# The last sixteen steps of a segment softmax: one running sum in a PSUM bank, or one sum per step added by VectorE

## The edit

In the last two batches (`TAIL` is step 816) PE starts a fresh sum in one of the three `q_edge` banks, which the finished products no longer need. DVE computes `acc[block] = acc[block] * keep + bank` for each step, and at the first step of each of the two batches scales the block's sums in `acc` by `factor` first. ACT hands the running sum over once, at step 815, and then neither copies nor scales. In the prepare phase four semaphores now count the writes of the seven `kv` slots in pairs, instead of seven.

```diff
-        kv_out = [core.sem(f"p_kv_out{j}") for j in range(SB)]
+        kv_out = [core.sem(f"p_kv_out{j}") for j in range((SB + 1) // 2)]
...
-                        dve.wait_ge(kv_out[n % SB], 16 * (n // SB))
+                        dve.wait_ge(kv_out[n % SB // 2], (16 if n % SB == SB - 1 else 32) * (n // SB))
...
+        kept, handed, tail_done = core.sem("a_kept"), core.sem("a_handed"), core.sem("a_tail")
+        TAIL = STEPS * (BATCHES - 2)
...
-                    if n != 1 or not has(B, n, -LAG - 1):
+                    if n != 1 or not has(B, n, -LAG - 1) or B >= BATCHES:
                         return
...
+                def add_sum(n, B):
+
+                    r = STEPS * B + n - LAG - 2
+                    if not TAIL <= r < STEPS * BATCHES:
+                        return
+                    blk = dve.value_load(core.block_of[0:1, r:r + 1], min_val=0, max_val=BLOCKS - 1)
+                    own_sum = core.acc[:, bass.ds(blk * W, W)]
+                    dve.wait_ge(mm_done, r + 1)
+                    if r == TAIL:
+                        dve.wait_ge(handed, 1)
+                    else:
+                        dve.wait_ge(tail_done, r - TAIL)
+                    if r % STEPS == 0:
+                        dve.wait_ge(p_done, r // STEPS + 1)
+                        f = factor[:, r // STEPS % DEPTH, :]
+                        dve.tensor_tensor(core.acc[:, bass.ds(blk * W, HEADS)], f, core.acc[:, bass.ds(blk * W, HEADS)],
+                                          ALU.mult)
+                        sums = core.acc[:, bass.ds(blk * W + HEADS, D)].rearrange("p (h k) -> p h k", h=HEADS)
+                        dve.tensor_tensor(sums, f.unsqueeze(2).to_broadcast([P, HEADS, DH]), sums, ALU.mult
+                                          ).then_inc(scaled, 1)
+                        dve.wait_ge(scaled, r // STEPS + 1)
+                    dve.scalar_tensor_tensor(out=own_sum, in0=own_sum, scalar=core.keep[:, r:r + 1],
+                                             in1=q_edge[r % 3][:, 0:W], op0=ALU.mult, op1=ALU.add).then_inc(tail_done, 1)
...
                         score(at, c, n, B)
+                        add_sum(n, B)
...
+                    if at(STEPS, r) >= TAIL:
+                        past = at(STEPS, r) - TAIL
+                        pe.wait_ge(prod_done, STEPS * BATCHES)
+                        if past >= 3:
+                            pe.wait_ge(tail_done, past - 2)
+                        for u in range(2):
+                            mm = pe.matmul(q_edge[at(STEPS, r) % 3][:, 0:W], onehot[:, slot, u, :],
+                                           kv_ring[:, 2 * slot + u, D - HEADS:2 * D], start=(u == 0), stop=(u == 1))
+                        mm.then_inc(mm_done, 1)
+                        return
                     need(pe, kept, at(STEPS, r))
...
+                    if STEPS * B + n - LAG - 1 == TAIL - 1:
+                        blk = act.value_load(core.block_of[0:1, TAIL - 1:TAIL], min_val=0, max_val=BLOCKS - 1)
+                        act.wait_ge(mm_done, TAIL)
+                        act.copy(core.acc[:, bass.ds(blk * W, W)], total[:, 0:W]).then_inc(handed, 1)
+                        return
+                    if STEPS * B + n - LAG - 1 >= TAIL:
+                        return
```

More of the change, by code:

```diff
@@ L291, in _ @@
                     sp.wait_ge(s["qkv"], n + 1)
-                    sp.dma_start(d["kv_table"][n * P:(n + 1) * P, :], kv[:, n % SB, :]).then_inc(kv_out[n % SB], 16)
+                    sp.dma_start(d["kv_table"][n * P:(n + 1) * P, :], kv[:, n % SB, :]).then_inc(kv_out[n % SB // 2], 16)
                     if n == 4:
@@ L303, in _ @@
                 sp.wait_ge(small_in, 16 * SMALL)
-                for j in range(SB):
-                    sp.wait_ge(kv_out[j], 16 * ST)
+                for j in range((SB + 1) // 2):
+                    sp.wait_ge(kv_out[j], (16 if 2 * j == SB - 1 else 32) * ST)
             @block.vector
@@ L757, in phase_attention @@
             core.sem("a_" + n) for n in ("apart", "onehot", "tp", "onehotT", "q_edge", "prod", "att", "pv", "mm"))
-        kept = core.sem("a_kept")
+        kept, handed, tail_done = core.sem("a_kept"), core.sem("a_handed"), core.sem("a_tail")
+        TAIL = STEPS * (BATCHES - 2)
         turned, segmax_done, ends_turned, ends_done, carry_done, carried, diff_scans, diff_done, diff_turned = (
```

## What the kernel has to compute

```python
att = jnp.einsum('mhd,mhd->mh', Q[receivers], K[senders]) * INV_SQRT_DK
seg_max = jax.ops.segment_max(att, receivers, num_segments=N)
e = jnp.exp(att - jax.lax.stop_gradient(seg_max)[receivers])
denom = jax.ops.segment_sum(e, receivers, num_segments=N)[receivers]
attention = jnp.where(denom > 0, e / denom, jnp.zeros_like(e))
out = jax.ops.segment_sum(attention[:, :, None] * V[senders], receivers, num_segments=N)
return out.reshape(N, H * DV) @ W_ff.T + b_ff
```

## Where the time went without the edit

| what | value |
|---|---|
| device time, median of 3 | 2978.31 us (2977.51 to 2981.5) |
| profiled execution, own time | 2982.14 us |
| its span | 2980.3 us |
| mean granted TensorE clock | 0.955 of full |
| PE busy | 2613.3 us, 88% |
| DVE busy | 2315.6 us, 78% |
| ACT busy | 1955.9 us, 66% |
| POOL busy | 2008.9 us, 67% |

### One profiled run, no edit

How to read it: one execution, slowest core, us unless ns; L and a number is a source line. 1 busy time by engine, 2 the same in 40 slices (tenths; PEclk the granted TensorE clock), 3 DMA queues, 4 the chain that set the end, 5 groups by cost and what they waited for, 6 DMA issues and landing times. The chain is left out here.

```text
span 2980.3 us, 52781 instructions
## 1 busy us (share of the span) xinstructions
PE 2613.3 (88%) x12050; PEld 2004.4 (67%) x12050; DVE 2315.6 (78%) x5298; ACT 1955.9 (66%) x6002; POOL 2008.9 (67%) x2023
## 2 busy tenths in 40 slices
PE   8979999998999899999889989999997663699998
PEld 4547766766667677667667666666765442588887
DVE  7858999999899899999999999999996474233333
ACT  1138888888888788888888888888885232222222
POOL 2047777777777777777777777777774056477776
PEclk9989999999999999999999999999997576899999
DMA  5567777777777777777777777777777175544442
GB/s 174 105 201 213 213 213 212 214 213 212 215 213 213 213 213 212 213 214 212 213 213 214 213 213 212 212 214 213 212 214 131 51 148 105 131 68 68 65 67 38
DMA packets 241331, 529.27 MB, mean 178 GB/s; under 512 B 63826, under 2 KB 122052, under 8 KB 240805
## 3 DMA queue, kind: packets, MB, share of 16 engines
q0 software_dynamic: 158576, 464.36, 57.7%
q1 hardware_dynamic: 75813, 54.89, 7.9%
q10 hardware_dynamic: 6672, 6.95, 0.8%
HBM read 485.79 MB, written 43.90 MB: 178 GB/s over the span
## 5 line engine op out<-in xcount | busy, mean ns | idle before, releaser
L794 POOL DMA_INDIRECT a_kv_ring<-kv_table,a_meta x1664 | 1595.0, 959 | 625.8 <-issue 452.6
L941 PE MATMUL a_total<-a_kv_ring,a_onehot 128*128 128x264 f32 x3328 | 950.7, 409 | 142.4 <-DVE a_total L888 127.8
L925 PE MATMUL a_q_edge<-acc,a_onehotT 128*128 x3328 | 900.5, 394 | 43.1 <-DVE a_prod L810 28.4
L941 PEld LDWEIGHTS a_total<-a_kv_ring,a_onehot 128*128 128x128 f32 x3328 | 579.9, 194 | 269.8 <-DVE a_kv_ring L876 149.8
L925 PEld LDWEIGHTS a_q_edge<-acc,a_onehotT 128*128 128x128 f32 x3328 | 590.7, 192 | 244.6 <-issue 180.3
L810 DVE TENSOR_TENSOR a_prod<-a_q_edge,a_kv_ring 128x512 f32<-128x512 f32 x832 | 567.3, 682 | 175.2 <-DVE a_att L819 81.0
L876 DVE TENSOR_TENSOR a_kv_ring<-a_p,a_kv_ring 128x512 f32<-128x512 f32 x832 | 563.0, 678 | 26.0 <-ACT a_p L1053 25.7
L1012 ACT ACTIVATE a_onehot<-iota_bf,a_meta 128x128 f32<-128x128 bf16 x1664 | 576.0, 402 | 10.6 <-DMA a_meta<-meta_table 10.6
L1031 ACT COPY acc<-a_total 128x264 f32 x832 | 314.7, 378 | 381.4 <-PE a_total L941 341.9
L819 DVE TENSOR_REDUCE a_att<-a_prod 128x16 f32<-128x512 f32 x832 | 557.8, 670 | 0.4
L1022 ACT ACTIVATE a_onehot<-a_onehot,ones 128x256 f32<-128x256 f32 x832 | 434.3, 522 | 0.1
(11 more groups left out here) (279 smaller groups left out, 2116.5 us busy)
## 6 DMA issues: line engine op xcount, KB each, us to landing
a_kv_ring<-kv_table,a_meta POOLq DMA_INDIRECT x1664, 3.8
kv_table<-p_kv SPq DMA_DIRECT2D x49, 256.0 KB, 2.4
w<-in_W SPq DMA_DIRECT2D x16, 512.0 KB, 4.9
a_begins<-begins_table SPq DMA_DIRECT2D x104, 64.5 KB
n_x<-in_x SPq DMA_DIRECT2D x49, 128.0 KB, 5.5
out<-acc SPq DMA_DIRECT2D x49, 128.0 KB
z_table<-n_z SPq DMA_DIRECT2D x49, 128.0 KB, 5.8
p_x_t<-in_x ACTq DMA_DIRECT2D x6, 896.0 KB, 6.7
```

Of the source, the lines that this page charges most:

```text
L794: pool.indirect_dma_start(kv_ring[:, 2 * slot + u, :], None, d["kv_table"], bass.IndirectOffsetOnAxis(ap=meta[:, c, 2 * n + u:2 * n + u + ...
L925: mm = pe.matmul(q_edge[(c * STEPS + s) % 3][:, u * D:(u + 1) * D], onehotT[:, s % 2, u, :], core.acc[:, bass.ds(blk * W + (W + HEADS), D) ...
L941: mm = pe.matmul(total[:, 0:W], onehot[:, slot, u, :], kv_ring[:, 2 * slot + u, D - HEADS:2 * D], start=False, stop=True, skip_group_check ...
```

## Measured

New time over old: 0.9902, so faster.

The changed kernel takes 2948.55 us (median of 4 runs, 2946.09 to 2954.28) against 2978.28 us before (2977.51 to 2981.5). The ratio is 0.9902, with a 95% interval of 0.989 to 0.9914. The profiled execution took 2950.24 us, with a span of 2948.4 us and a mean granted clock of 0.969. The time lies inside the predicted range, and the gain of 29.7 us is larger than the likeliest gain of the prediction, 21 us.

What follows compares the result with a forecast made beforehand. The prediction took a one-bank chain at clock 0.50 as the bound: 16 x (3.10 - 2.0) = 17.6 us, some 17 after small terms, likeliest gain 21 with the clock's possible return, so 2957 us, range 2947 to 2965 us.

Steps and rivals of the forecast that it cites:

- likeliest gain: Whole kernel: 21 us, between some 17 us at the lower clock and towards 30 us if the higher clock returns.
- The bound and the path: Last sixteen steps: a chain through one bank, 3.10 us a step, all on the path to the node phase.
- The step at the lower clock: Last sixteen steps: PE's passes alone, about 2.0 us instead of 3.10, saving 17.6 us over 16 steps.
- The return of the clock: Last sixteen steps: busier PE may regain the higher clock for part of the steps; chance a bit under one half.
- The prediction's own upper case: Last sixteen steps: with the higher clock granted again, a step of 1.2 to 1.4 us and a gain towards 30 us.
- DVE as the bound at full clock: Last sixteen steps: DVE's multiplication of 0.65 us and addition of 0.45 us bound a step of 1.2 to 1.4 us.
- The rival: Last batches: DVE waits for PE's sums before maxima and multiplications; step over 3.1 us, kernel 2985 us; 0.02 for slower.
- The paired semaphores: Prepare phase: waiting for a write six blocks back instead of seven should cost nothing.

## Looking back

### Why the prediction was right, and which term was too small

All sizes here are of the drain, which is the last seventeen sums up to the node phase, read from one trace each. A step is one sum to the next in the steady part, and the clock is that of a window there. The medians of the whole kernel stand beside them. The kernel before took 2978.28 us beside the change and 2976.51 us beside the other kernels.

| kernel | a step, us | clock | drain, us | median, us |
|---|---|---|---|---|
| before: PE, ACT's copy and scaling, PE | 3.10 | 0.50 | 53.6 | 2978.28, 2976.51 |
| the same, one unused matmul per step | 2.13 | 1.00 | 39.1 | 2961.09 |
| DVE adds, PE waits for it | 2.88 | 0.51 | 49.1 | 2973.46 |
| the same, one unused matmul per step | 1.91 | 1.00 | 36.1 | 2961.08 |
| the change: DVE adds, PE goes on in another bank | 1.00 | 1.00 | 24.3 | 2948.55 |

**The main cause.** PE may start the next sum while DVE adds the last one, and this does two things at once: it takes the handover out of PE's path, and it keeps PE dense enough that the granted clock comes back from 0.50 to 1.00. With the overlap taken out and all else kept, the drain took 49.1 us instead of 24.3, and the kernel 2973.46 us instead of 2948.55. The 29.2 us saved split along the table, by rounded numbers: 53.6 - 49.1 = 4.5 us for one addition by DVE in place of ACT's two operations, 49.1 - 36.1 = 13.0 us for the clock, and 36.1 - 24.3 = 11.8 us for the overlap itself. About 1 us of the 4.5 is the clock's too, since one sum of that kernel ran at 1.13 instead of 2.10 us. On the old chain the clock was worth 53.6 - 39.1 = 14.5 us. The order of the terms is a choice, and no run shows the overlap at the lower clock. An estimate for it: sixteen sums at the 1.84 us from start to start that was seen once at half clock, and 3.1 us from the last sum to the node phase as in the waiting kernel, make 32.5 us. Taken in that order the overlap would be worth some 17 us and the clock some 8.

**The bound and the path, right.** The prediction said that a chain through one bank, 3.10 us a step at half clock, bound the drain, and that all of it lay on the path to the end. The drain became 29.2 us shorter and the kernel 29.7 us faster. Before, PE waited 1.01 us for ACT in nearly every step; after, ACT is in none of the sixteen.

**The step at the lower clock, 2.0 us, was never seen for long.** The forecast's sum was 16 steps times 3.10 - 2.0 us, 17.6 us, for a change that stays at half clock. That state ended during the first fresh sum. The one distance from sum to sum that was measured in it was 1.84 us.

**The return of the clock, the term that was mis-sized.** The prediction gave it a bit under one half and for a part of the steps, and put 21 us as the likeliest gain between 17 and 30. In the trace the clock rises at about 2306.15 us, near the end of the first of the sixteen new sums, and stays at 1.00 to the end of the drain. The prediction's own upper case, a gain towards 30 us, is what came. The 21 us were a mean of two cases and described neither; the time fell in the range, near its fast end, because the range took in both.

**DVE as the bound at full clock, right, and its step too long.** The prediction put DVE's two operations at 0.65 and 0.45 us and the step at 1.2 to 1.4 us; measured were 0.60 us and 0.40 us from start to start, 1.00 us in all. The addition's own record says 0.48 to 0.49 us, longer than the 0.40 us after which the next operation starts. The records of these operations overlap, so the length of a record is too much for a sum of steps. What the prediction didn't say is how close PE comes: its own passes at full clock take some 0.97 us a sum, so the two engines are nearly level.

**The rival, right in kind and small in effect.** The strongest way to a slower kernel was that DVE, working in order, would stand waiting for PE and delay the maxima. It does wait, 1.56 us for PE's first fresh sum before its first scaling of the sums in `acc`. But the last batch's weights came at 2316.12 us, 13.3 us after the sum of step 815, and not 25.0 us after it as before. Part of that is ACT's leaving the chain: with PE made to wait for each addition, at half clock, they came 17.2 us after it. In both kernels ACT was then waiting for DVE's multiplications, and no longer busy with the sums.

**The paired semaphores, right.** Put alone into the kernel before, they gave 2978.89 us, with a ratio of 1.0002 (0.9989 to 1.0015) to it and the same drain.

**What is left.** The last but one batch takes longer than the last: from 2302.8 to 2316.4 us, 13.6 us, against 10.7 us from there to the node phase. In it stand the maxima of the last batch, which go back and forth between PE, ACT and DVE. Whether that part could be shortened was not tried.

### What to carry to other kernels

Where two engines hand one PSUM bank back and forth, look at the granted clock beside the waits: a good part of what can be saved may be the clock that PE loses by waiting in it, here 13.0 of the 29.2 us in the order of the table. An unused matmul in PE's gaps shows how much: here one of 0.61 us per step made the kernel 15.4 us faster without taking anything from the chain. Let the next sum start fresh in another bank and add outside PSUM where the adding engine has time; a quicker handover with the same serial wait gave 3.0 us of the median, where the change gave 28.0 us against the same kernel before.

For a bound by an engine that works without idle time, take the distance from start to start from the timeline and not the length of a record.

### What the runs showed of the hardware that was not expected

- The busy share of PE as the windows print it doesn't tell the clock. The change with PE made to wait for each addition had PE busy for 17.74 of 24.00 us at a clock of 0.51. The chain of before with one unused matmul per step had 17.40 of 24.00 us at 1.00: a sum took 1.13 us there instead of 2.10, and the unused matmul made up for it.
- Cycling through three banks did not bring the clock down: it stayed at 1.00 over 18 us from 2309 to 2327. The Trainium skill, "TensorE: Matmul & The Clock Gate", section "A second HAM failure mode: psum-queue depth-cycling", tells of a bf16 kernel that cycles through PSUM banks and whose clock goes up and down because PE stops briefly between the groups. Here PE does stop between the fp32 sums of the changed kernel, 0.38 us at 2320.91, and the clock holds.
- A rise of the clock can be lost within a few us. In the change with PE made to wait, the clock rose after two sums in a row, one sum took 1.13 us, and after a wait of 1.68 us the next one took 2.10 us again.
